# Cross attention of a four-stage block: packed score pairs, value products in one block, key copies on VectorE, semaphores per quarter and a step order per layer

## What was changed

`scores` takes two quarters at once and alternates between them. `heads` waits for all four turned quarters and then takes the quarters in turn, innermost, so that neighbouring products go to different column groups. The copy of the keys with bias and parity, four ScalarE activations, becomes two VectorE operations; the small table `bk` goes. Semaphores for exponentials, reciprocals, normalised and turned quarters are one per quarter, so quarters need not be handled in rising order. Each engine gets one step order for layer 0 (`step`) and one for layer 1 (`step_masked`); in layer 1 the output runs two steps behind the scores, and ScalarE copies three of the four turned quarters. `sums` and `mean` hold a place for every batch.

```diff
+        def steps(eng, step):          # BEHIND, AHEAD = 4, 2
+            for i in range(-AHEAD, BEHIND):
                 step(i, i % 2)
+            with eng.Fori(0, (NB - AHEAD - BEHIND) // 2) as k:
+                step(k * 2 + BEHIND, 0)
+                step(k * 2 + BEHIND + 1, 1)
+            for i in range(NB - AHEAD, NB + BEHIND):
                 step(i, i % 2)
+        def do(what, i, par, off, *args):
+            if not isinstance(i, int) or 0 <= i + off < NB:
+                what(i + off, (par + off) % 2, *args)
...
-            def scores(b, u, q):
-                if q == 0:
+            def scores(b, u, q0):
+                if q0 == 0:
                     pe.wait_ge(q_ready, b + 1)
                     pe.wait_ge(k_ready, b + 1)
-                elif q == 1:
                     pe.wait_ge(v_ready, b + 1)
-                elif q == 2 and not (isinstance(b, int) and b < 2):
-                    pe.wait_ge(x_added, b - 1)
-                elif not (isinstance(b, int) and b < 1):
-                    pe.wait_ge(s_read, (b - 1) * NQ + q + 1)
+                else:
+                    if later(b, 2):
+                        pe.wait_ge(x_added, b - 1)
+                    if later(b, 1):
+                        pe.wait_ge(s_read[3], b)
                 for c in range(KC):
+                    for q in (q0, q0 + 1):
                         ins = nc.tensor.matmul(psS[:, q, ...], qT[u][32 * q:32 * q + 32, c, :], kT[u][...], tile_position=(32 * q, 0))
...
-            def heads(b, u, q):
-                pe.wait_ge((pT_even, pT_odd)[q % 2], b * 2 + q // 2 + 1)
+            def heads(b, u):
+                for q in range(NQ):
+                    pe.wait_ge(pT_ready[q], b + 1)
                 for c in range(KC):
                     for e in range(2):
+                        for q in range(NQ):
                             ins = nc.tensor.matmul(psA_h[32 * q:32 * q + 32, c, :], vv[u][:, NQ * c + q, e, :], pT[q][...], tile_position=(0, 32 * q))
...
             # TensorE, layer 0
+                do(scores, i, par, 0, 0)
+                do(turn_tokens, i, par, 1)
+                do(turn, i, par, -1, 0)
+                do(scores, i, par, 0, 2)
+                do(turn, i, par, -1, 1)
+                do(queries, i, par, 1)
+                do(turn, i, par, -1, 3)
+                do(turn, i, par, -1, 2)
+                do(keys, i, par, 1)
+                do(heads, i, par, -1)
+                do(values, i, par, 1)
+                do(output, i, par, -1)
             # TensorE, layer 1
+                do(output, i, par, -2)
+                do(turn, i, par, -1, 1)
+                do(scores, i, par, 0, 0)
+                do(turn, i, par, -1, 0)
+                do(scores, i, par, 0, 2)
+                do(keys, i, par, 1)
+                do(turn, i, par, -1, 2)
+                do(turn, i, par, -1, 3)
+                do(queries, i, par, 1)
+                do(heads, i, par, -1)
+                do(values, i, par, 1)
+                do(turn_tokens, i, par, 2)
...
             # ScalarE, layer 0 (exponentials in the order 0, 2, 1, 3)
+                do(copy_xT, i, par, 1)
+                do(exponentials, i, par, 0, 0)
+                do(copy_pT, i, par, -1, 1)
+                do(exponentials, i, par, 0, 2)
+                do(copy_pT, i, par, -1, 3)
+                do(exponentials, i, par, 0, 1)
+                do(copy_q, i, par, 1)
+                do(copy_oT, i, par, -1)
+                do(exponentials, i, par, 0, 3)
             # ScalarE, layer 1: copy_oT -2; exponentials -1: 2, 3; copy_pT -1: 0; copy_xT +1;
             # copy_pT -1: 1; exponentials 0: 0; copy_pT -1: 3; exponentials 0: 1; copy_q +1
...
+            def copy_k(b, u):          # VectorE
+                dve.wait_ge(k_done, b + 1)
+                for c in range(KC):
+                    ins = nc.vector.scalar_tensor_tensor(out=kT[u][:, c, :, :], in0=psK[:, c, None, :].to_broadcast([P, 2, T]),
+                                                         scalar=xb[:, 1, c:c + 1], in1=parity[:, :, None].to_broadcast([P, 2, T]),
+                                                         op0=ALU.add, op1=ALU.mult)
+                ins.then_inc(k_ready, 1)
...
             # VectorE, layer 0: maxima 0, 1; mean; reciprocal 3 of i-1; maxima 2, 3; copy_pT 0; reciprocal 0;
             # copy_pT 2; reciprocal 2; copy_k; normalise; square; reciprocal 1; copy_v; variance; add_output
             # VectorE, layer 1: add_mask 0; mean; reciprocal 3 of i-1; maximum 0; normalise; add_mask 1, 3; maximum 1;
             # copy_pT 2; add_mask 2; maximum 3; reciprocal 1; maximum 2; square; copy_v; reciprocal 0; copy_k;
             # variance; add_output; reciprocal 2
```

More of the change, by code:

```diff
@@ L67, in cross_attention @@
         oT = [sb(f"oT{u}", [P, KC, T]) for u in range(2)]
-        bk = sb("bk", [P, KC, 2])
-        sums = [sb(f"sums{u}", [P, 2]) for u in range(2)]
-        mean, spare = sb("mean", [P, 1]), sb("spare", [P, D])
+        sums, mean = sb("sums", [P, NB, 2]), sb("mean", [P, NB])
+        spare = sb("spare", [P, D])
         psS = ctx.enter_context(nc.psum_tensor(n + "psS", [P, NQ, 512], F32))
@@ L88, in cross_attention @@
         v_done, v_ready = sem("v_done"), sem("v_ready")
-        s_done, s_masked, nm_ready = sem("s_done"), sem("s_masked"), sem("nm_ready")
-        exp_done, rr_ready, pn_ready = sem("exp_done"), sem("rr_ready"), sem("pn_ready")
-        p_turned, pT_even, pT_odd = sem("p_turned"), sem("pT_even"), sem("pT_odd")
+        s_done = sem("s_done")
+        s_masked = [sem(f"s_masked{q}") for q in range(NQ)]
+        nm_ready = [sem(f"nm_ready{q}") for q in range(NQ)]
+        exp_done = [sem(f"exp_done{q}") for q in range(NQ)]
+        rr_ready = [sem(f"rr_ready{q}") for q in range(NQ)]
+        pn_ready = [sem(f"pn_ready{q}") for q in range(NQ)]
+        p_turned = [sem(f"p_turned{q}") for q in range(NQ)]
+        pT_ready = [sem(f"pT_ready{q}") for q in range(NQ)]
         taken = sem("taken")
@@ L99, in cross_attention, with later @@
         block = ctx.enter_context(nc.Block())
-        def steps(eng, step, last, first=1):
-            turns = (last - 3 - first) // 2
-            for i in range(first):
+        BEHIND, AHEAD = 4, 2
+        def steps(eng, step):
+            for i in range(-AHEAD, BEHIND):
                 step(i, i % 2)
[L106 to L109, removed]
+            with eng.Fori(0, (NB - AHEAD - BEHIND) // 2) as k:
+                step(k * 2 + BEHIND, 0)
+                step(k * 2 + BEHIND + 1, 1)
+            for i in range(NB - AHEAD, NB + BEHIND):
                 step(i, i % 2)
[L112 to L119, removed]
+        def do(what, i, par, off, *args):
+            if not isinstance(i, int) or 0 <= i + off < NB:
+                what(i + off, (par + off) % 2, *args)
+        def later(b, n):
+            return not isinstance(b, int) or b >= n
         @block.sync
@@ L138, in turn_tokens @@
                 pe.wait_ge(xn_ready, b + 1)
+                if later(b, 1):
+                    pe.wait_ge(q_ready, b)
                 for c in range(KC):
@@ L156, in keys @@
                 pe.wait_ge(ctx_in[u], (b - u) * 8 + 16)
-                if not (isinstance(b, int) and b < 1):
-                    pe.wait_ge(s_read, (b - 1) * NQ + 1)
+                if later(b, 1):
+                    pe.wait_ge(s_read[0], b)
                 project(psK, 1, cT[u]).then_inc(k_done, 1)
             def values(b, u):
-                if not (isinstance(b, int) and b < 1):
-                    pe.wait_ge(s_read, (b - 1) * NQ + 2)
+                if later(b, 1):
+                    pe.wait_ge(s_read[1], b)
                 for c in range(KC):
@@ L166, in values @@
                 ins.then_inc(v_done, 1)
-            def scores(b, u, q):
-                if q == 0:
+            def scores(b, u, q0):
+                if q0 == 0:
                     pe.wait_ge(q_ready, b + 1)
                     pe.wait_ge(k_ready, b + 1)
-                elif q == 1:
                     pe.wait_ge(v_ready, b + 1)
-                elif q == 2 and not (isinstance(b, int) and b < 2):
-                    pe.wait_ge(x_added, b - 1)
-                elif not (isinstance(b, int) and b < 1):
-                    pe.wait_ge(s_read, (b - 1) * NQ + q + 1)
-                for c in range(KC):
[L179 to L182, removed]
+                else:
+                    if later(b, 2):
+                        pe.wait_ge(x_added, b - 1)
+                    if later(b, 1):
+                        pe.wait_ge(s_read[3], b)
+                for c in range(KC):
+                    for q in (q0, q0 + 1):
+                        ins = nc.tensor.matmul(psS[:, q, c * 2 * T:(c + 1) * 2 * T], qT[u][32 * q:32 * q + 32, c, :],
+                                               kT[u][32 * q:32 * q + 32, c, :, :], start=True, stop=True,
+                                               tile_position=(32 * q, 0))
+                        if c == KC - 1:
```

(190 more changed lines are left out.)

## What the kernel has to compute

```python
def _L1_xattn_ref(v, k, q, mask, Wq, bq, Wk, bk, Wv, bv, Wo, bo):
    qh = _split_heads(q @ Wq.T + bq)          # 16 heads of 16
    kh = _split_heads(k @ Wk.T + bk)
    vh = _split_heads(v @ Wv.T + bv)
    scores = jnp.einsum('bhsd,bhtd->bhst', qh, kh) / jnp.sqrt(jnp.asarray(DEPTH, jnp.float32))
    scores = scores + mask * -1000000000.0    # not in _L0_xattn_ref
    attn = jax.nn.softmax(scores, axis=-1)
    out = jnp.einsum('bhst,bhtd->bhsd', attn, vh)
    out = out.transpose(0, 2, 1, 3).reshape(b, -1, D_MODEL)
    return out @ Wo.T + bo
...
x = x + _L0_xattn_ref(_layernorm(x, axis=-1), ctx_1024, ctx_1024, ...)
x = x + _L0_ffn_ref(_layernorm(x, axis=-1), ...)
x = x + _L1_xattn_ref(ctx_1024, ctx_1024, _layernorm(x, axis=-1), mask_1x1xSxS2_fk1, ...)
x = x + _L1_ffn_ref(_layernorm(x, axis=-1), ...)
```

## The kernel as it stood

| | |
|---|---|
| time, median of 3 | 3399.76 us (3397.32 to 3403.19) |
| profiled execution, its time | 3392.21 us |
| profiled execution, its span | 3390.4 us |
| mean granted TensorE clock over the span | 0.95 |
| TensorE matmul busy, over the span | 3041.6 us (90%) |
| VectorE busy | 2239.2 us (66%) |
| GpSimd busy | 1511.5 us (45%) |
| ScalarE busy | 1474.3 us (43%) |
| granted clock, 130 to 330 us (in layer 0) and 2430 to 2650 us (in layer 1) | 1.00 and 1.00 |

### One profiled run, no edit

How to read it: one execution, slowest core, us unless ns; L and a number is a source line. 1 busy time by engine, 2 the same in 40 slices (tenths; PEclk the granted TensorE clock), 3 DMA queues, 4 the chain that set the end, 5 groups by cost and what they waited for, 6 DMA issues and landing times. The chain is left out here.

```text
span 3390.4 us, 68996 instructions
## 1 busy us (share of the span) xinstructions
PE 3041.6 (90%) x18532; PEld 2580.2 (76%) x18532; DVE 2239.2 (66%) x6310; ACT 1474.3 (43%) x5204; POOL 1511.5 (45%) x1896
## 2 busy tenths in 40 slices
PE   5989869999999999999999999968888868999980
PEld 4777657888888888888888888856777668999980
DVE  4555438777777777777777777766777665555534
ACT  4888732333333333333333333327888613333320
POOL 3454443444444344444444444433444305666657
PEclk9999959999999999999999999989999859999995
DMA  2000041222122111222112111220000012222214
GB/s 83 11 11 11 7 146 56 69 78 82 69 69 69 69 69 69 72 79 79 69 69 69 69 69 69 75 84 18 11 11 11 23 48 83 81 80 70 81 45 145
DMA packets 113884, 209.63 MB, mean 62 GB/s; under 512 B 10690, under 2 KB 41668, under 8 KB 113220
## 3 DMA queue, kind: packets, MB, share of 16 engines
q1 hardware_dynamic: 106244, 188.56, 16.3%
q0 software_dynamic: 6912, 18.88, 2.0%
q10 hardware_dynamic: 576, 0.53, 0.1%
HBM read 142.91 MB, written 27.27 MB: 50 GB/s over the span
## 5 line engine op out<-in xcount | busy, mean ns | idle before, releaser
L989 DVE SCALAR_TENSOR_TENSOR X<-ea_psE,ea_gn,X 128x256 f32<-128x256 f32 x1536 | 613.7, 475 | 65.6 <-PE ea_psE L1065 47.1
L970 DVE SCALAR_TENSOR_TENSOR raw<-ea_psE,ea_G,raw 128x128 f32<-128x128 f32 x1536 | 439.7, 342 | 28.6 <-PE ea_psE L1037 25.6
L319 POOL TENSOR_TENSOR x_pr<-x_pr,x_rr 128x512 f32<-128x512 f32 x256 | 276.1, 1082 | 405.2 <-DVE x_rr L382 402.4
L904 POOL TENSOR_TENSOR raw<-raw 128x128 f32<-128x128 f32 x256 | 146.3, 571 | 667.3 <-DVE raw L970 667.3
L1037 PE MATMUL ea_psE<-W,xs 128*128 128x512 f32 x1536 | 407.8, 405 | 0.0
L1037 PE MATMUL ea_psE<-ea_W,xs 128*128 128x512 f32 x1536 | 407.7, 405 | 0.0
L1065 PE MATMUL ea_psE<-ea_W,ea_cs 128*128 128x512 f32 x1536 | 380.1, 400 | 0.0
L1065 PE MATMUL ea_psE<-W,ea_cs 128*128 128x512 f32 x1536 | 379.8, 400 | 0.0
L890 ACT ACTIVATE raw<-ea_psE,ea_gn 128x256 f32<-128x256 f32 x512 | 201.0, 475 | 332.6 <-PE ea_psE L1065 332.6
L1065 PEld LDWEIGHTS ea_psE<-ea_W,ea_cs 128*128 128x128 f32 x1536 | 280.7, 188 | 64.8 <-DVE X L989 1.0
L1065 PEld LDWEIGHTS ea_psE<-W,ea_cs 128*128 128x128 f32 x1536 | 281.0, 188 | 64.2
(11 more groups left out here) (185 smaller groups left out, 5853.0 us busy)
## 6 DMA issues: line engine op xcount, KB each, us to landing
xs<-xs_dram SPq DMA_DIRECT2D x66, 1024.0 KB, 5.6
ea_stage<-in_hw SPq DMA_DIRECT2D x64, 288.0 KB, 5.4
ea_W<-ea_split SPq DMA_DIRECT2D x64, 288.0 KB, 2.5
W<-ea_split SPq DMA_DIRECT2D x64, 288.0 KB, 2.5
ff_stage<-in_fw SPq DMA_DIRECT2D x32, 512.0 KB, 4.1
y_dram<-ff_yr SPq DMA_DIRECT2D x40, 256.0 KB
x_cT<-in_ctxT SPq DMA_DIRECT2D x64, 128.0 KB, 2.0
xs_dram<-ei_xs SPq DMA_DIRECT2D x32, 256.0 KB, 2.0
```

The costliest lines, as they stand in the source:

```text
L319: nc.gpsimd.tensor_tensor(pr[u][:, q], pr[u][:, q], rr[u][:, q, :, None].to_broadcast([P, HQ, T]), ALU.mult).then_inc(pn_ready, 1)
L904: nc.gpsimd.tensor_tensor(vv[b], va[b][0], va[b][1], ALU.add).then_inc(v_done, 1)
L970: ins = nc.vector.scalar_tensor_tensor(out=acc, in0=src, scalar=w, in1=acc, op0=ALU.mult, op1=ALU.add)
L989: nc.vector.scalar_tensor_tensor(out=xb, in0=src, scalar=gn[:, b, 2 * j + e:2 * j + e + 1], in1=xb, op0=ALU.mult, op1=ALU.add).then_inc(ad ...
```

## Expected

TensorE was taken to pace both attention layers. Value products (1.0 us) and idle time before the transposes (0.9 us) gave 1.9 us a step, 61 us a layer over 32 steps, 122 us in all: 3280 us, range 3225 to 3340 us.

## Measured

New time over old: 0.9578, so faster.

The kernel went from 3399.64 us to 3255.66 us (medians of four executions each; 3253.62 to 3260.87 after), a ratio of 0.9578 with a 95% interval of 0.9561 to 0.9595: 144 us less, where 122 us were forecast. The profiled execution took 3254.83 us over a span of 3252.9 us.

The account below looks back on a forecast made before the run.

Parts of the forecast that it names:

- TensorE as the bound: TensorE sets the pace of both attention layers, with steps of 11.89 us in layer 0 and 12.2 us in layer 1.
- Packing the scores: Score products of both layers: packing them in pairs should be worth nothing, as three quarters already run beside each other.
- The value products: Value products on TensorE: rotating column groups takes 2.46 us to an estimated 1.5 us, 1.0 us less a step.
- The idle time before the turned quarters: TensorE's idle time before the transposes, 1.16 us (layer 0) and 1.27 us (layer 1) a step: 0.9 us won in each layer.
- the key move: Key copies leave ScalarE, four records of 450 ns a step; ScalarE drops to about 9 us, VectorE stays near 9.
- The way to a slower kernel that was feared: Scores wait for copied values and VectorE's keys: about 2.5 us round trip against 1.9 won, 3438 us; chance of slower 0.08.

## Afterwards

### Why the prediction was right in its direction, and where it was too small

The main cause: TensorE, 90% busy before, set most of the pace of both attention layers, and the change shortened the step by 2.2 us in layer 0 (11.89 to 9.7) and 2.3 us in layer 1 (12.2 to 9.9). The largest part is the rotation of the value products over the four quarters: their block went from 2.39 to 1.02 us in each step, and putting only their old order back costs 78 us. Differences between kernels are taken here from their ratios to the kernel before, which was timed beside each; they are known to about 8 us.

**TensorE as the bound: right in layer 0, only in part in layer 1.** The forecast was that TensorE paces both layers. In the kernel before, the rotation alone, 1.4 us less work a step, shortened the step of layer 0 by 1.39 us and that of layer 1 by 0.6 us, with a new wait of 0.73 us for ScalarE there. After the change it is busy 98% of layer 0. In layer 1 VectorE, busy 94%, has taken the pace over: from the scores' start through VectorE's work to its key copies and to the next scores is a loop of 1.13 + 8.64 + 0.10 = 9.87 us, the whole step, and TensorE idles about 0.5 us in it. That fits the changed kernel with the old order of the value products put back: it lengthened that step by 0.97 us and not by the 1.35 us that the block grew.

**Packing the scores is worth nothing: right.** The forecast read this from three quarters whose 12 records, one quarter after another, took 1.15 us where one quarter's 4 took 1.12. With the packing alone undone the kernel took 3259.51 us against 3255.66, a difference within the noise, and a pair 1.07 us instead of 1.06.

**The value products: this term was mis-sized.** The forecast put the block at 1.5 us, "limited by weight loads", so 1.0 us won a step; no row or run shows such a limit. Measured from first record to the first of what follows, the block took 2.39 us before (207.98 to the values' record below, and the same in layer 1) and 1.02 us after, 1.37 us a step. In the two kernels where this order alone was changed it was 2.36 us by quarter and 1.01 us rotated.

```profile
210.37 1.13 PE L165 MATMUL x_psS<-xw,x_cT 128*128 128x256 f32 x4
```

The weight loads shrank as well. Weight loads of that block in layer 0, in the timelines of the kernel before and of the kernel after:

```profile
207.98 2.19 PEld L196 LDWEIGHTS x_psA<-x_pT,x_vv 128*32 128x32 f32 x32
```

```profile
207.28 0.84 PEld L205 LDWEIGHTS x_psA<-x_pT,x_vv 128*32 128x32 f32 x32 [0.25 <-issue]
```

32 loads pass in 0.84 us when neighbours go to different column groups, so the 2.19 us of before was not a price that they must pay; whether loads or products held the pace in the old order was not separated. The extra 0.37 us a step is 24 us over 64 steps, about the gap between 122 us forecast and 144 measured. By the run with the old order put back, the rotation is worth 78 us where 64 were forecast, and the other parts bring 66 us where 58 were. The Trainium skill, in "TensorE: Matmul & The Clock Gate", section "Part 3: Packing small matmuls — row/col tiling", says that products at different tile positions run concurrently in the array; the trace agrees where neighbours differ in their column group, with the same 32 records in 1.01 us rotated, against 2.36 us in runs of eight on one group.

**The idle time before the turned quarters: right in size, half right in its reason.** The forecast counted 0.9 us a step in each layer, from the new order and from ScalarE losing the key copies. Of the step's shortening, 2.2 less 1.37 is 0.8 us in layer 0, and 2.3 less 1.37 is about 0.9 us in layer 1. But the two reasons are not alike, so the size came out partly by luck. Before, the second pair of transposes in layer 0 waited 1.16 us for VectorE's copy out of the same PSUM half. With the value products rotated and the keys moved to VectorE, but the old step order, that wait stayed at 1.16 us, the waits of layer 1 for VectorE and GpSimd stayed at 1.27 us a step, and the ratio to the kernel before was 0.9819 against 0.9827 without the move: ScalarE's relief alone is worth nothing that can be told. The new order with its semaphores takes the waits away, even with the key copies left on ScalarE: it sets the transposes apart, with scores, queries or keys between, so that the copies run meanwhile. It does not win all of them. In layer 0 the transposes, first records to what follows, take 2.19 us a step (0.53, 0.49 and 1.17) where they took 1.86 (twice 0.93), and in layer 1 new waits of 0.5 us a step came.

**What the key move is for.** The forecast had ScalarE drop to about 9 us a step and VectorE stay near 9. They came to 8.95 us (199.38 us in 220, at 9.88 us a step) and 9.3 us in layer 1. With the new order and the key copies left on ScalarE the kernel took 3293.11 us, by its ratio 34 us more than the changed kernel, since ScalarE, busy 96%, then sets the step of layer 1, where the output product waits 0.87 us for its copy. Put ahead of the attention-output copy in layer 0 and of the query copy in layer 1 instead, the same four activations cost 69 us: in layer 0 the output product then waits 0.94 us. So the 144 us divide, in one order of adding things, into 59 us for the rotation in the old order, 51 us for the new order and its semaphores (0.9827 to 0.9677), and 34 us for the key copies. The parts help each other: the rotation is worth 59 us in the old order and 78 in the new, where in layer 1 it waits 0.24 us for a turned quarter and not 0.73. The new order was not run without its quarter semaphores, nor layer by layer, so its 51 us are not divided further. Nor are the 34 us the price of the keys alone: in layer 1 ScalarE had also taken a third turned quarter, and the keys were not tried on it without that one.

**The way to a slower kernel that was feared,** a round trip of about 2.5 us added to each step by keys and values from a busy VectorE, came at about a tenth of that size, and in the steady steps of layer 1 only. The scores there start 0.10 us behind the end of VectorE's key copies, but the idle time ahead of them is 6.0 us over some 22 steps, 0.3 us each. The 2.5 us had been read from no row.

### What to carry to other kernels

Where small products go to separate column groups of TensorE, make the group the innermost loop: the same instructions took 1.01 us instead of 2.36 us. Read a dense engine's step by the starts of its records and add up where each piece went; the shortening of a block and the waits that move show at once. After a gain, look for the loop that now closes the step: in layer 1 it runs through VectorE, so a still shorter block on TensorE should win little there, which was not run. Before moving work off an engine, ask whether its sum or its order binds: the key move was worth nothing that could be told in the old order, 34 us in the new one, and the place of the same copies within ScalarE's order another 35 us.

### What the runs showed of the hardware beyond that

Row groups and column groups did not behave alike. Score products on 32 rows cost the same in sequence by quarter (1.07 us for a pair of quarters) and alternating (1.06 us); value products on 32 columns cost 2.36 us in sequence and 1.01 us alternating. The runs are of different length (four records of a quarter against eight), the column products accumulate in pairs, and their four groups share one PSUM bank where each quarter's scores have their own; which of these makes the difference was not tried.
